# Dealing the shared PSUM banks anew in a scan, gating and attention pipeline: a residual, two transposes and an expert's emptying moved to other steps

### What does this kernel compute?

```python
def scan_layer(x):                      # on layernorm(x)
    xp = einsum('bld,kd->blk', x, W_x)  # 64 low-rank values, 16 of B, 16 of C
    dt = softplus(einsum('blr,dr->bld', xp[..., :64], W_dt) + b_dt)
    # per step t:
    h = exp(dt_t * A) * h + dt_t * B_t * x_t
    y_t = einsum('bdn,bn->bd', h, C_t)
    return y + x * D_param

def expert_attention(hidden):           # on layernorm(x)
    rw = _gating(hidden, sim_matrix, gates)            # softmax over the open experts
    q = einsum('bte,bted->btd', rw, einsum('btc,ecd->bted', hidden, q_proj))   # k, v alike
    scores = where(causal, einsum('bqd,bkd->bqk', q, k) / 8, -inf)
    attn = einsum('bqk,bkd->bqd', softmax(scores), v)
    mixed = attn[:, :, None, :] * rw[..., None]
    return einsum('bted,edc->btc', mixed, o_proj)

x = x + scan_layer(layernorm(x))
x = x + expert_attention(layernorm(x))
```

### What does the change do?

The residual additions of output tile 0 move from step 1 to step 0 (behind the statistics of the step), and that of tile 1 stays in step 1 but now stands behind the end of the statistics. The transposes of queries and keys, still in step 5, are issued ahead of the last output projection, and ScalarE copies them out directly behind the copy of the values, ahead of the normalized input and the gating's exp. ScalarE empties the first expert in step 6, ahead of the scores' exponentials, where it did so in step 7; the emptying now stands behind the step's second decay factor. The banks of a dozen uses are exchanged: the last output projection, for one, takes bank 0, which the projection of tile 2 used just before it.

```diff
-FIRST_EXPERT = 7
+FIRST_EXPERT = 6
 MIX_AT = {1: 2, 2: 3}
 OUT_AT = {0: [0, 1], 4: [2], 5: [3]}
-RESIDUAL_AT = {1: [0, 1], 5: [2], 6: [3]}
+RESIDUAL_AT = {0: [0], 1: [1], 5: [2], 6: [3]}
...
-    ("output", "op0:2 op1:0"), ("stat", "stat:1"),
-    ("attend", "e13.0:3 e13.1:2"),
-    ("attend", "e14.0:0 e14.1:1"), ("project", "xh.0:3 xh.1:2"),
-    ("attend", "e15.0:0 e15.1:1"),
-    ("project", "logit:3"), ("output", "op2:2"),
-    ("output", "op3:0"), ("attend", "q:1 k:2"),
-    ("project", "e0.0:1 e0.1:2"), ("attend", "s0:0 s1:3"),
+    ("output", "op0:0 op1:2"), ("stat", "stat:1"),
+    ("attend", "e13.0:3 e13.1:0"),
+    ("attend", "e14.0:2 e14.1:1"), ("project", "xh.0:3 xh.1:0"),
+    ("attend", "e15.0:2 e15.1:1"),
+    ("project", "logit:3"), ("output", "op2:0"),
+    ("attend", "q:2 k:1"), ("output", "op3:0"),
+    ("project", "e0.0:2 e0.1:1"), ("attend", "s0:0 s1:3"),
...
@@ ScalarE
+                    if "scan" in on and n + 1 < NS:
+                        decay(i, n + 1, 1, dt)
                     if "project" in on and n == FIRST_EXPERT:
...
-                    if "scan" in on and n + 1 < NS:
-                        decay(i, n + 1, 1, dt)
...
                             a.activation(vv[:], qkv[:, :, 2 * HD:3 * HD].unsqueeze(2).broadcast_to([P, T, 2, HD]),
                                          ACT.Copy).then_inc(v_twice, 1)
+                            wait_filled(act, i, "q")
+                            a.activation(qT[:], shared("q")[0:HD, :], ACT.Copy, scale=-HD ** -0.5).then_inc(freed("q"), 1)
+                            empty(i, "k", kT[:], shared("k")[0:HD, :])
...
-                    if "attend" in on and n == 5:
-                        wait_filled(act, i, "q")
-                        a.activation(qT[:], shared("q")[0:HD, :], ACT.Copy, scale=-HD ** -0.5).then_inc(freed("q"), 1)
-                        empty(i, "k", kT[:], shared("k")[0:HD, :])
@@ VectorE
+                    if "stat" in on and n == 0:
+                        moments(i)
+                    if "stat" in on and n == 1:
+                        refine(i)
                     for t in RESIDUAL_AT.get(n, []) if "output" in on else []:
...
-                    if "stat" in on and n == 0:
-                        moments(i)
-                    if "stat" in on and n == 1:
-                        refine(i)
@@ TensorE
+                    if "attend" in on and n == 5:
+                        for k in range(2):
+                            wait_read(pe, i, f"e{NE - 1}.{k}")
+                        for k in range(2):
+                            turn(i, "qk"[k], [qkv[:, t, k * HD:(k + 1) * HD] for t in range(T)])
                     if "output" in on:
...
-                        if n == 5:
-                            for k in range(2):
-                                wait_read(pe, i, f"e{NE - 1}.{k}")
-                            for k in range(2):
-                                turn(i, "qk"[k], [qkv[:, t, k * HD:(k + 1) * HD] for t in range(T)])
```

### What does the profiler show before the change?

One profiled execution on the slowest core, in us unless ns is written; L12 is line 12 of the kernel. 1 busy time (PEld: TensorE's weight loads), 2 busy tenths in 40 slices (PEclk: granted clock), 3 DMA queues, 4 the chain that ended last, 5 costly groups with the idle time before them and its releaser, 6 DMA issues.

```text
span 1543.5 us, 29771 instructions
## 1 busy us (share of the span) xinstructions
PE 1290.5 (84%) x10740; PEld 1116.3 (72%) x10740; DVE 1275.5 (83%) x2807; ACT 895.4 (58%) x1918; POOL 1295.3 (84%) x638
## 2 busy tenths in 40 slices
PE   2454969889897988889898988989798988989996
PEld 1334857868786877878787786868687787878884
DVE  3867997989898898989899898989899898989540
ACT  2666666575656657565665747566665757564211
POOL 2999978999989899989989898998999899987022
PEclk9956979999999999999999999999999999999997
DMA  4231303325161413416160332516151331512132
GB/s 159 96 151 42 152 29 108 100 103 148 42 207 42 145 64 139 111 50 200 42 200 27 140 91 93 156 42 207 42 152 57 144 106 65 171 42 57 43 83 69
DMA packets 75093, 159.03 MB, mean 103 GB/s; under 512 B 7425, under 2 KB 57794, under 8 KB 66498
## 3 DMA queue, kind: packets, MB, share of 16 engines
q1 hardware_dynamic: 74946, 157.12, 31.8%
HBM read 113.58 MB, written 9.44 MB: 80 GB/s over the span
## 4 chain that ended last, share of the span: by engine, by line
PE 33%; DVE 25%; issue 14%; ACT 11%; POOL 10%; DMA 6%; SPq 1%; DVEq 0%; ACTq 0%; POOLq 0%
PE mb L1112 17%; DVE h L865 11%; PE hT L1099 5%; POOL yside L479 5%; DMA late<-rw_rows 4%; DVE acc L909 3%; ACT ytmp L586 3%; PE mb L1131 3%; PE mb L1121 3%; POOL mixT L491 3%; POOL v L468 2%; DMA rw_rows<-rwT 2%; DVE y L889 1%; ACT norm L692 1%; PE mb L1228 1%
## 5 line engine op out<-in xcount | busy, mean ns | idle before, releaser
L865 DVE TENSOR_TENSOR_SCAN h<-abar,v 128x512 f32<-128x512 f32 x512 | 620.0, 1212 | 10.3 <-POOL v L468 8.7
L1112 PE MATMUL mb<-whi,xhi 128*128 128x192 f16 x2048 | 514.7, 251 | 95.2 <-ACT acc L633 36.5
L572 ACT ACTIVATE abar<-dt,negA 128x512 f32<-128x512 f32 x480 | 333.8, 696 | 390.4 <-DVE h L865 386.7
L468 POOL TENSOR_TENSOR v<-u,bb 128x1024 f32<-128x1024 f32 x224 | 528.1, 2362 | 4.7 <-DMA u<-u_next 4.4
L1112 PE MATMUL mb<-whi,xlo 128*128 128x192 f16 x2048 | 514.6, 251 | 0.0
L1112 PE MATMUL mb<-wlo,xhi 128*128 128x192 f16 x2048 | 514.4, 251 | 0.0
L479 POOL TENSOR_TENSOR yside<-yside,ytmp 128x768 f32<-128x768 f32 x224 | 413.4, 1845 | 104.6 <-ACT ytmp L586 103.1
L909 DVE SCALAR_TENSOR_TENSOR acc<-mb,rws,acc 128x192 f32<-128x192 f32 x896 | 313.4, 407 | 86.9 <-PE mb L1112 86.6
L1099 PE MATMUL hT<-ident,h 128*128 128x128 f32 x2048 | 296.3, 293 | 102.6 <-ACT ytmp L586 49.1
L1099 PEld LDWEIGHTS hT<-ident,h 128*128 128x128 f32 x2048 | 249.3, 152 | 132.7 <-DVE h L865 98.6
L1112 PEld LDWEIGHTS mb<-whi,xhi 128*128 128x128 f16 x2048 | 204.7, 100 | 107.2 <-ACT acc L633 40.2
(11 more groups left out here) (134 smaller groups left out, 1265.7 us busy)
## 6 DMA issues: line engine op xcount, KB each, us to landing
bb<-b_rows SPq DMA_DIRECT2D x64, 1024.0 KB, 8.5
late<-rw_rows SPq DMA_DIRECT2D x64, 512.0 KB, 7.6
xt<-x_dram SPq DMA_DIRECT2D x16, 512.0 KB, 5.8
dt<-dt_next SPq DMA_DIRECT2D x16, 512.0 KB, 6.8
u<-u_next SPq DMA_DIRECT2D x16, 512.0 KB, 7.5
late<-x2a SPq DMA_DIRECT2D x16, 512.0 KB, 2.9
late<-late SPq DMA_DIRECT2D x16, 512.0 KB, 3.8
out_dram<-outt SPq DMA_DIRECT2D x16, 512.0 KB, 2.9
```

The lines of the kernel that those rows point to most:

```text
L468: g.tensor_tensor(v[:, n % 4], src[:], bb[:, n, :].unsqueeze(1).broadcast_to([P, CH, L]), ALU.mult).then_inc(v_done, 1)
L572: a.activation(abar[half][:], src[:, half, :], ACT.Exp, scale=negA[:, half, n:n + 1]).then_inc(abar_done, 1)
L865: w.tensor_tensor_scan(h[:, n % 2, half, :], abar[half][:], v[:, n % 4, half, :], 0.0, ALU.mult, ALU.add).then_inc(scan_done, 1)
L1112: ins = m.matmul(dst, s[:, xs, c, t * P:(t + 1) * P], wt[:, c, e * QKV:(e + 1) * QKV], start=j == 0, stop=j == len(parts) - 1)
```

### How fast was the old version?

| | before |
|---|---|
| time, median of 3 runs | 1539.49 us (1539.07 to 1540.95) |
| the profiled execution, its own time | 1545.29 us |
| its span in the profile | 1543.5 us |
| TensorE busy | 1290.5 us (84%) |
| VectorE busy | 1275.5 us (83%) |
| GpSimd busy | 1295.3 us (84%) |
| ScalarE busy | 895.4 us (58%) |
| mean granted clock of TensorE | 0.949 of full speed |
| chain that ended last | PE 33%, DVE 25%, issue 14%, ACT 11%, POOL 10%, DMA 6% |

### Faster or slower?

Change in run time: -1.4%.

The changed kernel takes 1518.05 us (median; 1514.52 to 1523.35) against 1540.22 us: a ratio of 0.9858, 95% interval 0.9824 to 0.9892. That is 22 us less; 1523 us were predicted.

A forecast was written before the change was run, and what follows sets the result against it. TensorE and VectorE were taken to limit in turns: VectorE in steps 0 to 3, TensorE from step 7. 1.5 - 0.45 = 1.05 us per iteration, times 15, about 16 us, gave 1523 us, between 1502 and 1547.

The forecast's parts named there:

- the outcome to which the prediction gave a chance of 0.10: Whole kernel: the time stays the same, chance 0.10, beside 0.66 for faster and 0.24 for slower.
- first expert emptied a step sooner: Wait ahead of expert 1: 1.5 us of 2.34 us gained per iteration, as the exponentials hold the next turns.
- residual of tile 0 a step sooner: Steps 0 to 3: TensorE's 2.46 us wait for residuals; worth about nothing, since VectorE is full there.
- queries and keys ahead of the last projection, with its banks: Last output projection: starts 2.4 us later for projection 2's residual, queries give back 1.96 us; loss 0.45 us per iteration.
- The clock: Over expert 1: granted clock 0.89 over 15 us loses 1.65 us; some returns, the new wait may lower it; counted nothing.
- The way to the other side: Last projection, held by the residual at a lowered clock, delays VectorE and gating: 1.3 us per iteration lost, 1559 us; slower 0.24.

### Why was the prediction right, and where its terms were not?

Predicted were 1523 us, measured 1518.05: a gain of 22 us (1.4%) where 16 were forecast. Whoever counts less than 2% as no change has here the outcome to which the prediction gave a chance of 0.10, though its own 1523 us lies there too. The main cause of the gain is that ScalarE empties the first expert a step sooner. Done alone, it took the kernel before from 1543.08 us (measured again beside it) to 1507.19 us (0.9756); put back into step 7 in the changed kernel, the time rose to 1595.46 us (1.0318). Without it the rest of the change makes no gain, it loses 52 us.

Added one after the other, the three parts measured as follows. The change per iteration is the mean over the 12 iterations in which all stages run, from one trace of each kernel.

| part added | counted, us per iteration | measured, us per iteration | measured time, us |
|---|---|---|---|
| first expert emptied a step sooner | -1.5 | -2.03 | 1543.08 to 1507.19 |
| residual of tile 0 a step sooner | 0 | -0.47 | 1507.19 to 1501.25 |
| queries and keys ahead of the last projection, with its banks | +0.45 | +1.30 | 1501.25 to 1518.05 |
| sum | -1.05 | -1.20 | |

The shares hold for this order only: with the first expert in step 7 the other two parts cost 52 us, behind its earlier emptying 11 us.

- Residual of tile 0 a step sooner: said to be worth nothing, since VectorE is full in those steps. TensorE's wait of 2.46 us went, and waits of 1.86 us per iteration for ScalarE's scaling of the state and longer ones for the scan came in its place. Added to the expert's earlier emptying, the residual's step moved the time from 1507.19 to 1501.25 us, with intervals that just touch: little, as said, 6 us by the medians.
- Queries ahead of the last projection: said to trade a wait of 1.96 us for a start 2.4 us later, a loss of 0.45 us. The exchange of waits was right and the size was off. The projection waits 3.02 us for the residual of tile 2 in each iteration, and in 9 of 12 iterations it then runs at a lowered clock: it takes 5.2 to 6.8 us (5.52 on the mean of the 12) instead of 3.62, in one iteration 6.65 us at a mean granted clock of 0.54. Compared with the old order beside the same other parts, the first scores (the first matmul of queries with keys) come 1.39 us later behind the copy of the values. Where no fall lies ahead of them they come at 6.04 us in the changed kernel, against 5.36 with the old order, so 0.68 us of this is the waits, near the 0.45 counted, and the other 0.71 us is what the clock takes more than with the old order. With the wait filled by repeated transposes the projection ran at full clock in each of the 12 iterations and the kernel took 1507.6 us.
- First expert sooner: said to be worth 1.5 us of a wait of 2.34 us, because the scores' exponentials, now behind the emptying, would hold the next turns. They did not: expert 1 starts right behind these turns, without a wait. From the first scores to expert 1 it takes 2.49 us less with the expert alone and 2.18 us less in the changed kernel. Another 0.8 us came over expert 1, which no longer meets the lower clock (in 6 of 12 iterations before, in none after). With the expert alone the clock took this back: it fell over expert 0 in 9 of 12 iterations (3 before), and the first scores came 0.86 us later.
- The clock: counted as nothing, with the note that it could both come back and fall anew. Both happened. For the first expert nothing was about right, 0.8 us back and 0.86 us lost. For the last projection it was the term that was mis-sized, 0.71 us where nothing was counted. The way to the other side that the prediction named, the last projection held by the residual at a lowered clock and delaying VectorE, did come about: VectorE waits 5.20 us behind it in the iteration of the 6.65 us. It did not decide the sign, since the expert's emptying gained 2.03 us beside it.

What the waits alone cost is seen in two iterations without a fall of the clock between the copy of the values and the scores. First the kernel before (values copied at 1019.43), then the changed one (916.45):

```profile
1014.91 3.62 PE L1131 MATMUL mb<-wo,mixT 128*128 128x256 f32 x16
1018.37 1.23 PE L1140 MATMUL mb<-ident,qkv 128*64 128x128 f32 x8
1022.70 0.26 PE L1112 MATMUL mb<-whi,xhi 128*128 128x192 f16 x1 [2.24 <-ACT qT L700]
1024.79 0.49 PE L1121 MATMUL mb<-kT,qT 64*128 64x128 f32 x2
```

```profile
915.98 3.72 PE L1130 MATMUL mb<-wo,mixT 128*128 128x256 f32 x16 [3.01 <-DVE outt L1024]
922.48 0.49 PE L1120 MATMUL mb<-kT,qT 64*128 64x128 f32 x2
```

The first scores come 5.36 us behind the copy of the values before and 6.03 us after, 0.7 us later. That 0.45 us came near it was luck in part: its 2.4 us were read in an iteration in which the clock had fallen ahead of the last projection (0.51 over 3.4 us) and held it up. In 10 of 12 iterations the projection starts 4.53 us ahead of the copy of the values, and now 0.47, so 4.06 us later. More than the 1.96 us comes back for it, 2.24 us of wait for the copy of the queries in this iteration and the 1.23 us of the turns themselves, which now run ahead of the projection.

So the sum came out near the 1.20 us measured because terms were too small in opposite directions, the gains by 0.53 and 0.47 us and the loss by 0.85 us; that they balanced was luck. Outside the 12 iterations the first one with attention got shorter by another 5.7 us (89.5 to 83.8). It has no output projection yet, so nothing holds the queries' order there: with the expert alone it got shorter by 3.7 us, and the queries' order gave the other 2.0.

That the clock falls behind a wait of TensorE is seen in the runs: the same 16 matmuls took 6.65 us behind a wait of 3.02 us, and 3.62 us when the wait was filled with transposes. It does not fall behind each: in 3 of 12 iterations of the changed kernel the projection took 3.72 us behind a wait of the same length. The Trainium skill, page "TensorE: Matmul & The Clock Gate", section "A second HAM failure mode: psum-queue depth-cycling", tells of another kernel in which TensorE, going through PSUM banks, idles briefly between groups of matmuls often enough that its clock swings between the two levels. This case's traces agree in that the clock falls behind waits for a bank, with 0.54 over the projection and 0.63 over expert 1 in the kernel before.

What stays open: why the clock falls at one wait in one iteration and at another in the next, and why the kernel with the filled wait ahead of the last projection takes 5 us longer at its end than the changed one. Not tried were a bank of its own for the last projection, with which the new order might cost nothing, the residual's step without the first expert's, and the first expert's emptying without the decay factor ahead of it.

### What carries over to other kernels?

When banks are dealt anew, ask for each use not only which wait it ends but which one it starts: here the queries' order ended 1.96 us of waiting and began 3.02 us of it in a place that the scan stood behind. Price a stall of TensorE with the work that follows it at the lower clock, and look at many iterations, since a fall avoided at one wait can come back at another, and one iteration can hold a fall that most do not have. A change of several parts is best split: one part of this one was worth 2.4% of the time alone, and another took 1.5% back.

### What did the runs show of the hardware?

Work that is only repeated can cost nothing or less than nothing where it stands in a wait of TensorE: 24 more transposes per iteration in the wait ahead of the last projection made the changed kernel 10 us faster (1518.05 to 1507.6), and 16 more in the wait ahead of expert 1 left the kernel before at 0.9983. And the clock's fall moved about: filling the wait ahead of expert 1 took all 6 falls of 12 iterations away from there, and those ahead of the first scores rose from 3 to 6. The same wait of 3.0 us ahead of the last projection was met by a fall in 9 of 12 iterations and by none in 3.
